# Other places for the twelve stages of a head in a hand-braided order, and for two of its early streams

## The chip, the cores and the metric

One NeuronCore of a Trainium2 chip runs the whole program. The metric is the device time of one launch in microseconds (us). TensorE is called PE here, VectorE DVE, ScalarE ACT, GpSimd POOL and SyncE SP, which issues all DMAs.

## What is computed

Four blocks run one after the other on x of shape (2, 1024, 256), all in f32, each on a layernorm of x and each added to x: a gated delta-rule attention with 16 heads, a feed-forward block, a Mamba block, and the feed-forward block again. The change lies in the attention, whose core is:

```python
q, k, v = [short_conv(x @ W, conv) for ...]          # 4 taps, then silu, per head 128 wide
g = exp(-softplus(x @ Wfa @ Wfb + dt_bias) * exp(A_log))
beta = sigmoid(x @ Wb);  q, k = l2norm(q) * DK ** -0.5, l2norm(k)
def step(S, inp):                                     # over the 1024 positions
    S = S * gt[..., None]
    delta = (vt - einsum('bhk,bhkv->bhv', kt, S)) * bt[..., None]
    S = S + kt[..., None] * delta[:, :, None, :]
    return S, einsum('bhk,bhkv->bhv', qt, S)
o = o * rsqrt(mean(o * o, -1) + EPS) * norm_w * sigmoid(x @ Wga @ Wgb)
x = x + o @ Wo
```

## The kernel before

The scan is done in chunks of 64 positions. The unit of work is one head in one half of the sequence (512 positions, both batches at once): 32 units, called heads below. Each head passes through twelve stages: `conv(0)`, `conv(1)`, `conv(2)` (projection, four taps, silu, for k, q and v), `dots` (norms of k and q), `gating` (the decay g: softplus from Abs, Relu, Exp and Ln, then Exp), `turn_v`, `products` (six levels of products of k and R under the decay, in `bank3`), `inverse` (five products in `bank4` that invert the triangular part of each chunk, then two that join its halves), `turn_k`, `out_gate`, `state` (eight chunks in turn: prediction L567 and L576, solve L582, copy L1085, outer product L588, new state L841) and `output` (norm, transposes L611, product with Wo L620).

Each stage is written once per engine as a generator. Its `yield`s cut it into steps, and step k of a stage is the same step on PE, DVE, ACT and POOL. `braid` runs all generators of an engine in one order: next comes the step with the smallest place. A step's place is `100 * (g + lag) + at`, with lag and the list of `at` from the table `PLACES` (L38), one line for each stage in the order above. So a head starts every 100 units of place, some three heads are in flight, and the table sets the order of instructions on each of the four engines. Each engine works strictly in that order, and waits on semaphores where a value isn't there. SP's own order does not come from this table.

Banks 0 to 2 of PSUM are handed out in turn by `take` (PE) and `turn.next` (the readers), so each of these banks is free again when its reader is done, three takes later.

Two further streams are braided in with places of their own, `EARLY_AT` (L87): the first feed-forward tile (L1444 ff., `first_tensor` and its likes), which runs from about head 18 to head 27, and `front(0)`, the projections and convolutions of the first Mamba unit, which lies beside the last two heads. When all is done the engines meet at `all_over`, and the tail of the kernel (Mamba scan, feed-forward tiles) begins. The tail is not touched.

ACT computes Exp, Ln, Silu and Tanh from tables. The kernel asks for a set of tables by name in two stages: `SILU_TANH` ahead of the silu of k (L929, `conv(0)`, last step), `LN_EXP` in `dots` (L947, step 3). Where a function is used while the set in place doesn't hold it, the compiler adds an `ACT_TABLE_LOAD` at that line. The steps of ACT that matter here, with their lines: `gating` step 3 is Exp L981 and Ln L983, its step 5 is Exp L987; `dots` step 3 is L947 to L956; `inverse` copies its products to UM in L1022; `output` step 5 is Ln L1106 and Exp L1108, step 6 the eight scalings L1113; the last step of each `conv` is the silu L935.

Of the kernel before, what the change touches and what calls it, by code (L numbers as in the profile page):

```python
# [35 lines left out]
TILES = NB * T // SEG  # L36
UNITS = NB * NSEG
PLACES = [  # L38
# [15 lines left out]
]  # L54
FRONT_STEPS, FFN_STEPS = 44, 26
FRONT_AT = [
# [29 lines left out]
]  # L86
EARLY_AT = [  # L87
# [8 lines left out]
]  # L96
LN_EXP, SILU_TANH = "natural_log_exp_and_others", "silu_and_others"

# [2343 lines left out]
```

## Time and profile before

| | |
|---|---|
| median of 3 runs | 2460.5 us (2458.12 to 2461.63) |
| profiled execution | 2458.12 us, span 2456.3 us |
| mean granted TensorE clock | 0.965 of full |
| busy: PE / DVE / ACT / POOL | 89% / 78% / 68% / 52% |
| attention, up to its last products | to about 1771 us of the span |
| tail | from about 1776 us |

The busy share is an average over parts with different limits. In the attention the work repeats with each head, so one head's stretch, read engine by engine in order of time, shows what bounds it. "Idle before" in a row is how long the engine stood still ahead of it, and the arrow names what it waited for.

### The profile page before, as it was taken

The page shows a single profiled execution, that of the slowest core. Times are in us where ns is not written, and L with a number is a line of the kernel's source. Part 1 is how long each engine was busy: PE and PEld are TensorE (multiplying, and loading weights), DVE is VectorE, ACT ScalarE, POOL GpSimd, SP SyncE. Part 2 cuts the span into 40 slices and gives each one's busy share as a digit, 9 for nine tenths or more (in the row PEclk, how much of TensorE's full clock was granted, in tenths as well). Part 3 has the DMA queues.
Part 4 walks back from the last instruction along what each step waited for, and adds up shares of the span by engine and source line. Part 5 has one row for each costly group of instructions (what it writes and reads, how often), then busy time and mean ns, then how long its engine had stood idle before and what let it go on. Part 6 is the DMA issues. An engine that isn't in the chain of part 4 may idle for free.

```text
span 2456.3 us, 82995 instructions
## 1 busy us (share of the span) xinstructions
PE 2180.3 (89%) x36016; PEld 1264.4 (51%) x36016; DVE 1921.8 (78%) x3028; ACT 1672.0 (68%) x3550; POOL 1278.0 (52%) x1008
## 2 busy tenths in 40 slices
PE   6689999999999999999999999998788787888777
PEld 3356666666666666666665566665333232323223
DVE  3778888898888788887887788886368788898981
ACT  2668778777878787776776777876556677655522
POOL 0455555554565445543444445543057678867850
PEclk8899999999999999999999999999889999999889
DMA  1000000000000000000000000000171332525400
GB/s 60 23 10 14 14 14 25 14 14 14 25 14 13 14 24 13 20 20 20 20 23 27 27 13 14 14 8 27 51 186 35 94 83 66 133 52 121 103 9 9
DMA packets 49819, 90.80 MB, mean 37 GB/s; under 512 B 7980, under 2 KB 17964, under 8 KB 48944
## 3 DMA queue, kind: packets, MB, share of 16 engines
q1 hardware_dynamic: 49456, 85.50, 13.2%
q8 instruction: 285, 4.67, 0.8%
q14 instruction: 78, 0.64, 0.1%
HBM read 74.71 MB, written 10.76 MB: 35 GB/s over the span
## 4 chain that ended last, share of the span: by engine, by line
PE 57%; DVE 19%; issue 10%; POOL 6%; ACT 6%; DMA 1%; SPq 1%; POOLq 0%; DVEq 0%; ACTq 0%
PE bank L383 8%; PE bank L487 6%; DVE cv L669 5%; PE bank L454 5%; PE bank L620 4%; PE pair L588 4%; PE pair L567 3%; DVE bank L1852 3%; PE pair L582 3%; POOL dBu L2220 3%; PE bank L595 2%; DVE R L760 2%; PE bank L576 2%; PE bank L547 2%; PE bank L423 2%
## 5 line engine op out<-in xcount | busy, mean ns | idle before, releaser
L669 DVE SCALAR_TENSOR_TENSOR cv<-raw,taps,cv 128x1024 f32<-128x1024 f32 x288 | 375.3, 1312 | 20.6 <-ACT cv L923 19.2
L383 PE MATMUL bank<-xn,W 128*128 128x512 f32 x768 | 372.1, 609 | 0.9 <-ACT cv L923 0.9
L2220 POOL TENSOR_TENSOR dBu<-dtu_wide,Bn 128x1024 f32<-128x1024 f32 x128 | 301.6, 2372 | 48.1 <-DVE bank L1852 26.5
L1181 POOL TENSOR_TENSOR R<-kq,gate 128x1024 f32<-128x1024 f32 x32 | 76.7, 2398 | 427.7 <-PE bank L595 408.6
L1204 POOL TENSOR_TENSOR kq<-kq,tot 128x512 f32<-128x512 f32 x128 | 197.5, 1543 | 165.1 <-PE bank L454 165.1
L2106 ACT ACTIVATE bank<-dt_wide,m_A 128x512 f32<-128x512 f32 x256 | 172.5, 687 | 109.4 <-DVE hc L1860 72.3
L383 PEld LDWEIGHTS bank<-xn,W 128*128 128x128 f32 x768 | 136.8, 194 | 121.9 <-issue 119.9
L1206 POOL TENSOR_TENSOR R<-R,tot 128x512 f32<-128x512 f32 x128 | 199.5, 1559 | 0.0
L1085 ACT ACTIVATE vT<-pair 128x128 f32<-128x128 f32 x256 | 70.1, 274 | 147.6 <-PE pair L582 145.4
L922 ACT ACTIVATE raw<-bank 128x512 f32<-128x512 f32 x192 | 115.3, 600 | 78.3 <-PE bank L383 76.3
L454 PE MATMUL bank<-R,kq 128*32 128x64 f32 (+1 forms) x10240 | 134.5, 204 | 25.4 <-DVE DG L769 9.1
L487 PE MATMUL bank<-UM,Et 32*32 32x32 f32 (+1 forms) x8192 | 135.1, 211 | 22.8 <-issue 13.5
L454 PEld LDWEIGHTS bank<-R,kq 128*32 128x32 f32 x10240 | 115.9, 111 | 71.6 <-issue 51.3
L487 PEld LDWEIGHTS bank<-UM,Et 32*32 32x32 f32 x8192 | 114.4, 105 | 65.9 <-DVE Et L800 33.5
L841 DVE SCALAR_TENSOR_TENSOR Sx<-S,tot_chunk,pair 128x128 f32<-128x128 f32 x256 | 76.5, 340 | 86.5 <-PE pair L588 86.4
L588 PEld LDWEIGHTS pair<-vT,kT 64*128 64x128 f32 x1024 | 78.0, 186 | 111.5 <-issue 50.0
L1852 DVE TENSOR_TENSOR_SCAN bank<-bank,dBu 128x512 f32<-128x512 f32 x96 | 115.4, 1220 | 21.8 <-ACT bank L2106 21.3
L923 ACT ACTIVATE cv<-bank,taps 128x512 f32<-128x512 f32 x192 | 131.9, 687 | 0.0
L620 PE MATMUL bank<-tg,WO 128*128 128x512 f32 x256 | 131.7, 619 | 0.0
L588 PE MATMUL pair<-vT,kT 64*128 64x128 f32 x1024 | 127.2, 324 | 2.2 <-ACT vT L1085 2.2
L1852 DVE TENSOR_TENSOR_SCAN bank<-bank,carry,dBu 128x512 f32<-128x512 f32 x96 | 120.6, 1278 | 9.2 <-ACT bank L2106 9.2
L1627 PE MATMUL bank<-hc,sel 128*32 128x512 f32 x344 | 76.2, 676 | 55.2 <-POOL hc L2237 30.7
(297 smaller groups left out, 5593.0 us busy)
## 6 DMA issues: line engine op xcount, KB each, us to landing
dt_wide<-ssm_wide SPq DMA_DIRECT2D x60, 256.0 KB, 4.8
dtu_wide<-ssm_wide SPq DMA_DIRECT2D x60, 256.0 KB, 7.9
W<-in_head_w SPq DMA_DIRECT2D x32, 448.0 KB, 4.1
WO<-in_out_w SPq DMA_DIRECT2D x32, 192.0 KB, 2.4
ssm_wide<-hfa SPq DMA_DIRECT2D x8, 512.0 KB, 2.8
ssm_wide<-vc SPq DMA_DIRECT2D x8, 512.0 KB, 2.9
Bn<-ssm_rows SPq DMA_DIRECT2D x64, 64.0 KB, 4.3
Cn<-ssm_rows SPq DMA_DIRECT2D x64, 64.0 KB, 3.4
```

What stands on the lines that cost most here:

```text
L383: m = pe.matmul(psum[bank][:, :], w[:, (kind * KT + k) * P:(kind * KT + k + 1) * P], xn[:, k, b, cols], start=k == 0, stop=k == KT - 1)
L454: m = pe.matmul(o, block(kL[s], c, b, u), r)
L487: m = pe.matmul(out(quad(w), c), lhsT[quad(w), c, :], rhs(quad(w), c))
L588: m = pe.matmul(outer[:, b, :], kT[rows_of(b), c, :], vT[s][rows_of(b), c, :])
L620: pe.matmul(psum[bank][:, :], WO[s][:, (k + 1) * P:(k + 2) * P], tg[s][:, 4 * hh:4 * hh + 4, :].rearrange("p c n -> p (c n)")).then_inc(wo ...
L669: dve.scalar_tensor_tensor(cv[m % 2][:, :, :], raw[m % 2][:, :, i:i + SEG], taps[:, h, KQV[n], i:i + 1], cv[m % 2][:, :, :], MUL, ADD).the ...
L923: act.activation(cv[m % 2][:, b, :], psum[bank][:, :], ACT.Copy, scale=taps[:, h, KQV[n], KC - 1:KC]).then_inc(conv_seed.sem)
L1204: pool.tensor_tensor(Lv[:, :, 0, :], Lv[:, :, 0, :], spread(two[:, :, 1], 2, half), MUL).then_inc(up_l.sem)
L1206: pool.tensor_tensor(Rv[:, 1, :, 1, :], Rv[:, 1, :, 1, :], spread(two[:, :, 0], 2, half), MUL).then_inc(level.sem)
L1852: dve.tensor_tensor_scan(kept, h[:, :], dBu[p % AHEAD][:, jj, :], carry[:, b, i:i + 1] if seg else 0.0, MUL, ADD).then_inc(h_set.sem)
L2106: act.activation(psum[A_BANKS[at % NA]][:, :], dt_wide[n % 2][:, q, :], ACT.Exp, scale=m_A[:, i:i + 1]).then_inc(dA_set.sem)
L2220: pool.tensor_tensor(dBu[at % AHEAD][:, :, :], dtu_wide[n % 2][:, half * DT2:(half + 1) * DT2, :], spread(Bn[sg][:, :], 1, DT2), MUL).then ...
```

## The change

All twelve lines of `PLACES` and both lists of `EARLY_AT` get other numbers, two stages also another lag. No instruction's arithmetic, tile or semaphore changes. Two lines stand for the table (the first is `dots`, the second `gating`):

```diff
 PLACES = [
...
-    (0, [58.48, 58.48, 58.67, 58.67, 69.4]),
-    (0, [21.21, 53.55, 69.98, 72.31, 76.63, 76.63, 143.97]),
...
+    (0, [74.71, 74.71, 79.64, 83.32, 95.03]),
+    (0, [22.53, 62.02, 72.22, 72.22, 82.18, 88.37, 184.62]),
...
 EARLY_AT = [
...
-    [3238.73, 3250.29, 3250.29, 3251.72, 3253.25, 3259.14, 3263.0, 3270.96, 3270.96, 3283.25, 3294.7, 3304.84,
...
+    [3304.54, 3313.78, 3314.16, 3324.46, 3324.46, 3325.73, 3326.13, 3327.26, 3327.74, 3332.99, 3335.97, 3335.97,
...
```

The order that follows differs on PE, DVE and ACT; on POOL only one instruction of `front(0)` stands elsewhere.

First place: ACT, from the copy of the third inverse product (L1022, 128x512) of one head on, while the next head's gate is computed. Before:

```order
L1022 ACTIVATE UM<-bank 128x512
L947 ACT_TABLE_LOAD
L951 ACTIVATE knorm<-norms,biases 128x8
L955 ACTIVATE bs<-knorm 128x8
L956 ACTIVATE knorm<-knorm 128x8
L1085 ACTIVATE vT<-pair 128x128
L1022 ACTIVATE UM<-bank 128x512
L981 ACTIVATE sq<-sq 128x1024
L983 ACTIVATE sq<-sq,biases 128x1024
L1022 ACTIVATE UM<-bank 128x256
L1052 ACTIVATE kT<-bank 128x512
L1011 ACTIVATE BZ<-bank 32x256 x2
```

Now, in the same stretch:

```order
L1022 ACTIVATE UM<-bank 128x512
L1085 ACTIVATE vT<-pair 128x128
L981 ACT_TABLE_LOAD
L981 ACTIVATE sq<-sq 128x1024
L983 ACT_TABLE_LOAD
L983 ACTIVATE sq<-sq,biases 128x1024
L1022 ACTIVATE UM<-bank 128x256
L947 ACT_TABLE_LOAD
L951 ACTIVATE knorm<-norms,biases 128x8
L955 ACTIVATE bs<-knorm 128x8
L956 ACTIVATE knorm<-knorm 128x8
L1085 ACTIVATE vT<-pair 128x128
```

The asked-for set (L947) moved behind the gate's Exp and Ln. The set in place there is still that of the silu, so each of the two gets a table load of its own. In the whole program ACT's order holds 135 table loads before and 210 now: 32 each at L981 and L983, 11 more around the first feed-forward tile.

Second place: ACT, from the statistics of one head's output (L1106) on, at the first chunk of the next head's state. Before:

```order
L1106 ACTIVATE rstd_o<-osum,biases 128x8
L1108 ACTIVATE rstd_o<-rstd_o 128x8
L1052 ACTIVATE kT<-bank 128x512
L1085 ACTIVATE vT<-pair 128x128
L935 ACT_TABLE_LOAD
L935 ACTIVATE vc<-cv 128x2x8x64
```

Now:

```order
L1106 ACTIVATE rstd_o<-osum,biases 128x8
L1108 ACTIVATE rstd_o<-rstd_o 128x8
L935 ACT_TABLE_LOAD
L935 ACTIVATE vc<-cv 128x2x8x64
L1052 ACTIVATE kT<-bank 128x512
L1085 ACTIVATE vT<-pair 128x128
L1113 ACTIVATE cen<-cen,rstd_o 128x128 x8
```

The copies kT and vT, for which PE's outer product of the first chunk waits, moved behind the silu of v and its table load.

Third place: PE, from the second level of `products` (bank3, 32x16x2) on, over the second chunk of the state. Before:

```order
L454 MATMUL bank<-R,kq 32x16x2 x32
L567 MATMUL pair<-Sx,R 64x128 x2
L576 MATMUL bank<-Sx,R 64x128 x2
L435 MATMUL bank<-eye,vc 128x128 x4
L582 MATMUL pair<-vT,Yd 128x128
L435 MATMUL bank<-eye,vc 128x128 x4
L423 MATMUL bank<-hfa,W 128x512
L588 MATMUL pair<-vT,kT 128x128 x2
```

Now:

```order
L454 MATMUL bank<-R,kq 32x16x2 x32
L567 MATMUL pair<-Sx,R 64x128 x2
L576 MATMUL bank<-Sx,R 64x128 x2
L611 MATMUL bank<-eye,cen 128x128 x4
L435 MATMUL bank<-eye,vc 128x128 x4
L582 MATMUL pair<-vT,Yd 128x128
L547 MATMUL bank<-WO,hga 128x128 x4
L423 MATMUL bank<-hfa,W 128x512
L588 MATMUL pair<-vT,kT 128x128 x2
```

The transpose L611 of the scaled output, which reads what ACT's L1113 wrote, now comes one chunk earlier.

## Rows read from the trace of the kernel before

**Rows 1.** Busy time by stretch: start:end, length, engines, granted clock, DMA share, GB/s.

```profile
200.00:800.00 600.00, 579.08 (x13150) 388.63 (x13148) 514.83 (x914) 475.87 (x1099) 327.65 (x311) 1.00 0.05 16
1200.00:1400.00 200.00, 190.59 (x3925) 122.27 (x3928) 158.38 (x280) 141.29 (x321) 89.50 (x79) 1.00 0.07 19
1661.00:1665.00 4.00, 3.66 (x74) 3.05 (x74) 2.72 (x6) 1.01 (x4) 3.19 (x4) 0.61 0.50 122
```

**Rows 2.** PE in order of time, L475, once in each head: start us, us.

```profile
500.29 1.09 PE L475 MATMUL bank<-R,kq 128*32 128x64 f32 x32
...
548.42 1.09 PE L475 MATMUL bank<-R,kq 128*32 128x64 f32 x32
```

**Rows 3.** ACT groups over the whole span: busy us, mean ns, idle before.

```profile
L947 ACT ACT_TABLE_LOAD x32 | 41.1, 1283 | 0.6
```

**Rows 4.** ACT in order of time, inside the head that starts at 500.29.

```profile
511.22 0.30 ACT L951 ACTIVATE knorm<-norms,biases 128x8 f32<-128x8 f32 x1 [0.91 <-DVE norms L693]
...
512.13 0.59 ACT L1022 ACTIVATE UM<-bank 128x512 f32<-128x512 f32 x1
512.61 1.06 ACT L981 ACTIVATE sq<-sq 128x1024 f32<-128x1024 f32 x1
...
514.75 0.38 ACT L1022 ACTIVATE UM<-bank 128x256 f32<-128x256 f32 x1
...
517.14 1.15 ACT L987 ACTIVATE gate<-gate,neg_a 128x1024 f32<-128x1024 f32 x1
...
520.98 0.28 ACT L1099 ACTIVATE cen<-bank 128x128 f32<-128x128 f32 x1
...
525.20 0.60 ACT L1052 ACTIVATE kT<-bank 128x512 f32<-128x512 f32 x1 [0.70 <-PE bank L529]
...
525.98 1.28 ACT L935 ACT_TABLE_LOAD   x1
527.28 1.06 ACT L935 ACTIVATE vc<-cv 128x1024 f32<-128x1024 f32 x1
...
530.41 2.43 ACT L1113 ACTIVATE cen<-cen,rstd_o 128x128 f32<-128x128 f32 x8
```

**Rows 5.** PE in order of time, the same head.

```profile
506.90 0.49 PE L588 MATMUL pair<-vT,kT 64*128 64x128 f32 x4
...
509.63 0.26 PE L407 MATMUL bank<-kq 128*32 128x32 f32 x4 [0.66 <-issue]
...
510.40 1.10 PE L487 MATMUL bank<-UM,Et 32*32 32x64 f32 x64
...
515.33 0.75 PE L487 MATMUL bank<-Et,UM 32*32 32x32 f32 x64
...
520.20 1.88 PE L383 MATMUL bank<-xn,W 128*128 128x512 f32 x4
...
523.48 1.10 PE L454 MATMUL bank<-R,kq 128*32 128x64 f32 x64
...
527.04 0.49 PE L588 MATMUL pair<-vT,kT 64*128 64x128 f32 x4
527.97 0.77 PE L454 MATMUL bank<-R,kq 128*32 128x32 f32 x64 [0.44 <-DVE DG L769]
...
529.25 0.66 PE L435 MATMUL bank<-eye,vc 128*128 128x128 f32 x4
```

**Rows 6.** PE in order of time, where its clock fell, and near the attention's end.

```profile
1661.33 0.44 PE L576 MATMUL bank<-S,R 128*64 128x128 f32 x4 [0.58 <-DVE cen L857]
1661.70 1.81 PE L454 MATMUL bank<-R,kq 128*32 128x64 f32 x64
...
1736.85 4.86 PE L1601 MATMUL bank<-xn,w_x 128*33 128x512 f32 x7 [2.89 <-ACT xn L2034]
```

**Rows 7.** ACT in order of time, Ln then Exp of front(0) without a set asked for.

```profile
1690.30 1.28 ACT L1986 ACT_TABLE_LOAD   x1
...
1692.30 1.28 ACT L1988 ACT_TABLE_LOAD   x1
```

40 rows, old and new, of tables (EARLY_AT, PLACES) are left out of this document.

## The prediction

> **What bounds the kernel now.** I read the busy shares first (in the table of the section on the profile): PE leads with 89%, then DVE 78%, ACT 68%. They are averages, so the second view is the busy time by stretch [rows 1]. From 200 to 800 us PE is busy 579.1 of 600 us at the full granted clock (1.00, the 2.4 GHz level), DVE 514.8, ACT 475.9. So PE is the bound there, and idle for 20.9 us only. ACT has 124 us of idle time, but a sum doesn't say where it lies. The third view gives the time of a head, by an instruction that comes once in each [rows 2]: 548.42 - 500.29 = 48.1 us. The stretch then holds 600 / 48.1 = 12.5 heads, and PE idles 1.7 us in a head. From the first of 32 heads to the last are 31 such steps. The fourth view is ACT's own order inside a head [rows 4], and here lies the point of this case. From L951 at 511.22 to L1099 at 520.98 ACT's instructions stand end to end, in the trace as in the copied rows (the omitted ones fill the spaces), and the next gap is the 0.70 us ahead of 525.20. The copy at 514.75 ends at 515.13, and PE's fifth inverse product, which reads it, starts at 515.33 [rows 5]. ACT is just in time there, with nothing in hand.
>
> **What the change does, part by part.** PE, DVE and POOL get the same instructions in another order. ACT gets 75 more: a table load at L981 and one at L983 in each of 32 heads, and 11 around the first feed-forward tile. One load is 1.283 us [rows 3], together 75 x 1.283 = 96 us, or 2.57 us in each head. ACT's work in a head goes from 475.9 / 12.5 = 38.1 us to 40.7 us, 85% of 48.1. As a total that would be hidden. But both loads stand in the full stretch.
>
> First place. I set t = 0 where the copy of the third inverse product (L1022, 128x512) ends and PE starts the fourth. ACT then has one vT copy 0.2 us, L981 and L983 514.75 - 512.61 = 2.14, the two loads 2.57, and the next UM copy 0.38 [rows 3, 4]: 5.3 us. In the same time PE has the fourth inverse product, 1.0, and then exactly what stands before between 506.90 and 510.40 (L588, L404, L407 with an issue gap of 0.66, L567, L576), 3.5 [rows 5]: 4.5 us. Its next product reads the copy, so it waits 5.3 - 4.5 = 0.8 us. In a head without the issue gap, 1.5 us.
>
> Second place. From 5.3 on ACT has the load of L947 1.28, the three small ones and a vT copy 512.13 - 511.22 = 0.91, then L987 to L1037 520.98 - 517.14 less the vT copy now ahead = 3.67, and the four squares L1099 1.14: 12.3. The L922 behind them reads the projection L383. In the old order L383 ends 520.20 + 1.88 - 515.33 = 6.75 us after the fifth inverse product's start [rows 5]; the new one has half a `turn_v` (0.5) in between, so it ends at 5.3 + 7.25 = 12.55. ACT goes on at 12.6 with L922 to L1108; these and the squares fill 520.98 to 524.50, so 3.52 - 1.14 = 2.4 us, to 15.0. Now come the load and the silu of v, 1.30 + 1.09, to 17.4, and only then kT and vT, 525.98 - 525.20 = 0.78, to 18.2. PE reaches the outer product L588 of the first chunk 527.04 - 515.33 = 11.7 plus 0.5 after 5.3, at 17.5. It waits 0.7 us. Before, kT and vT stood ahead of the load, and L588 did not wait.
>
> Third place. L1113 follows with 2.43 us [rows 4], to 20.6. PE has after 18.2 L588 0.42 and then L454, L567, L576, 529.25 - 527.97 = 1.28 [rows 5], and stands at the moved L611 at 19.9: 0.7 us. Before, L611 came a chunk later.
>
> Ahead of the first place ACT's copies for the third and fourth inverse product now queue behind the silu of q with L922 and L923, and behind L1011, L1013, L974 and L976, which were moved there. I estimate 0.2 and 0.4 us; nothing in the rows shows such a queue, and it lies between 0 and 1.5.
>
> Sum in a head: 0.6 + 0.8 + 0.7 + 0.7 = 2.8 us. What goes away: the 0.44 us ahead of the second product, a wait for DVE's L769 [rows 5], is covered by PE's lateness, and some 0.2 us of smaller ones. Net 2.8 - 0.6 = 2.2 us, 31 x 2.2 = 68 us. Bounds of this term: below, 1.0 us in a head (the first place and little else), 31 us; above, the whole 2.57 us of loads and the second and third place, 3.9 us, 121 us.
>
> The other moves I cost at nothing. The products are spaced more evenly on PE. `turn_k` moved by 38 places, steps of `gating` and `turn_v` by up to 80, each still well ahead of its reader. If that cover fails, PE waits for a bank by some tenths in a head, inside the bounds.
>
> The two early streams. Around the first feed-forward tile PE is idle 9.4 us of 200 [rows 1]; with steps moved and 14 us of loads on ACT this can win or lose a part of that, -10 to +15 us over its length; I take 0. The first step of `front(0)` goes from place 3238.73 to 3304.54, and its projections (L1580, L1591) stand in one lump ahead of chunk four of the last head, no longer beside chunks zero to three. Before, PE waits 2.89 us for the silu behind them [rows 6]. I take 4 us more, between -3 and 12.
>
> The sum is made against the profiled execution: 2458.1 + 68 + 4 = 2530 us. That execution is 2.4 us under the median of the runs shown, so the forecast is 2532 us.
>
> **A page on the loads.** Ln and then Exp with no set asked for take a load each, 2.0 us from load to load [rows 7]. The Trainium skill (ScalarE: Activation LUTs, section "Table sets: the hidden batching unit") says to batch activations by set and that one set holds both exp and ln. By that rule the new order, which asks for the set only behind the pair, is the wrong way round; the trace agrees. The same page (section "What ACT_TABLE_LOAD costs") adds a drain of about 1380 ns, some 2.66 us for a switch. By an estimate from it the two loads would be 5.3 us in a head and the time some 2617 us. Here the silu at 527.28 starts 1.30 us after its load at 525.98 [rows 4], and no drain is seen.
>
> **Rivals.**
> - *The granted clock falls in each head.* Behind a gap of 0.58 us (and two shorter waits ahead of it) the clock stood at 0.61 on average from 1661 to 1665 [rows 1, 6], and L454 took 1.81 us where it takes 1.10 at the full clock [rows 5]. With the instructions behind it that is about 1.3 us for a fall. PE's new waits come in two pairs, 0.66 and 0.8, 0.7 and 0.7, much like those. One fall in a head is 31 x 1.3 = 40 us, 2572 us; two are 2612. Against it: the clock stays at 1.00 through the gaps of 0.66 and 0.44 us that are there now.
> - *ACT makes up for most of it.* ACT idles 10 us in a head outside the full stretch; it may come early to the first place, and one lateness may hide the next. Then a head costs 1.0 us more: 2460.5 + 31 + 4 = 2495 us. For it: each of my waits is under a us, the size of the errors of such a walk.
> - *The loads are hidden and the new spacing wins.* The place is the fifth inverse product: if PE comes to it 5.3 us or more after ACT's third copy, nothing waits there, and the even spacing can take away up to PE's 1.7 us of idle time in a head. Half of that is 31 x 0.85 = 26 us: 2435 us. It decides for faster only if the second and third place cost nothing either. ACT's total of 40.7 us in 48.1 allows it; its full stretch speaks against it.
> - *The drain of the page*, which the silu's row [rows 4] contradicts.
>
> **How the numbers follow.** The forecast 2532 us gets 0.53, the falling clock 0.16, the small loss near 2495 us 0.17, the win 0.08, no change within 0.2% (4.9 us, about what a measurement of this kernel can tell from none) 0.04, and the drain 0.02. Slower is 0.53 + 0.16 + 0.17 + 0.02 = 0.88. The bounds of the terms give 2460.5 + 31 - 13 = 2478 to 2460.5 + 121 + 27 = 2608; I take 2475 to 2600, which leaves out the win, no change, the upper part of the falling clock and the drain.
>
> **What would show it.** Right: 32 loads each at L981 and L983; 50.3 us from L475 to L475 near 500; ACT without a gap from the fourth inverse product's copy to L1113; PE waiting for ACT's UM copy ahead of the fifth inverse product by 0.8 us, for kT or vT at L588 of the first chunk by 0.7, for L1113 at L611 by 0.7. Wrong: a head of 48 us or less (the loads are hidden); a granted clock under 0.95 between 200 and 800 (the clock's case); PE waiting for POOL or DVE in place of ACT (another chain than mine); or an end of the attention that comes later than the heads explain (`front(0)` mis-sized).

## The result, and where the time is in the new profile

| | before | after |
|---|---|---|
| median | 2459.3 us (4 runs, 2455.89 to 2461.63) | 2525.1 us (4 runs, 2520.38 to 2527.91) |
| profiled execution, span | 2458.12, 2456.3 us | 2524.74, 2522.9 us |
| mean granted TensorE clock | 0.965 | 0.959 |

The ratio of after to before is 1.0267 (95% interval 1.0246 to 1.0287). The forecast was 2532 us. The total hides errors of opposite sign, which the experiments below bring out.

First the page of after: busy time by engine, and the chain that ended last, by engine.

```profile
PE 2184.5 (87%) x36016; PEld 1269.6 (50%) x36016; DVE 1933.8 (77%) x3028; ACT 1773.7 (70%) x3625; POOL 1226.5 (49%) x1008
...
PE 42%; ACT 22%; DVE 17%; issue 13%; POOL 5%; SPq 1%; DMA 1%; POOLq 0%; DVEq 0%; ACTq 0%
```

And the same chain line of before:

```profile
PE 57%; DVE 19%; issue 10%; POOL 6%; ACT 6%; DMA 1%; SPq 1%; POOLq 0%; DVEq 0%; ACTq 0%
```

PE is still the busiest engine, yet ACT's share of the chain went from 6% to 22%: PE now waits for ACT. The busy shares alone (ACT 70%) would not have told that.

The busy time by stretch of after; the line answers to the first of [rows 1]:

```profile
200.00:800.00 600.00, 556.81 (x12649) 373.23 (x12646) 492.10 (x879) 486.06 (x1075) 286.69 (x295) 0.99 0.05 16
```

PE idles 43.2 us of 600 where it idled 20.9. To see where the 66.6 us of span went, I took the starts of L475, which comes once in each of the 32 heads, and of L1498, with which the tail begins, from PE's timeline of both:

| stretch | before | after | difference |
|---|---|---|---|
| start to the first L475 | 108.1 | 110.7 | +2.6 |
| heads 0 to 14 | 683.9 | 712.5 | +28.5 (2.04 a head) |
| heads 14 to 18 | 208.1 | 209.7 | +1.6 (0.40 a head) |
| heads 18 to 27, with the feed-forward tile | 488.4 | 503.2 | +14.8 (1.65 a head) |
| heads 27 to 31 | 197.1 | 204.7 | +7.6 (1.9 a head) |
| last L475 to the tail's first L1498 | 90.8 | 103.4 | +12.6 |
| tail | 680.0 | 678.8 | -1.2 |

"Heads 0 to 14" is the time from the start of L475 in the first head to its start in the 15th. So the 31 head steps cost 52.6 us, not 68, and the end of the attention 12.6 us, not 4. The first line need not be the change: over the kernels of this document that stretch takes 108.1 to 112.4 us. Within the nine heads beside the tile the difference of a single head goes from -4.5 to +14.1 us, so only their sum is read.

The waits of PE from 260 to 790 us (us in total, times, longest us). Before, in that stretch:

```profile
PE bank L487 <- issue: 7.4, 9, 1.0
...
PE bank L454 <- DVE DG L769: 2.2, 5, 0.4
```

After:

```profile
PE bank L487 <- ACT UM L1022: 9.5, 19, 1.6
PE pair L588 <- ACT vT L1085: 8.5, 10, 0.9
...
PE bank L611 <- ACT cen L1113: 5.6, 10, 0.6
PE bank L487 <- issue: 3.6, 3, 1.6
```

The three places of the forecast are there, and no fourth. L454's wait for DVE is gone, hidden by PE's lateness; before, it came in every other head only. Over 530 / 50.9 = 10.4 heads the three are 0.91, 0.82 and 0.54 us in a head. The first figure holds two waits of L487, 0.21 us ahead of the fourth inverse product and 0.7 ahead of the fifth.

One head of after on PE, in order of time (start us, us, what; idle before and its releaser in brackets); it answers to [rows 2, 5]:

```profile
568.01 1.09 PE L475 MATMUL bank<-R,kq 128*32 128x64 f32 x32
...
578.31 1.10 PE L487 MATMUL bank<-UM,Et 32*32 32x64 f32 x64 [0.21 <-ACT UM L1022]
...
581.64 0.33 PE L404 MATMUL bank<-kq 128*32 128x64 f32 x9 [0.90 <-issue]
...
583.67 0.59 PE L487 MATMUL bank<-Et,UM 32*32 32x32 f32 x46 [0.50 <-ACT UM L1022]
...
597.40 0.49 PE L588 MATMUL pair<-vT,kT 64*128 64x128 f32 x4 [0.85 <-ACT vT L1085]
...
599.82 0.63 PE L611 MATMUL bank<-eye,cen 128*128 128x128 f32 x4 [0.56 <-ACT cen L1113]
...
618.74 1.09 PE L475 MATMUL bank<-R,kq 128*32 128x64 f32 x32
```

ACT in the same head; it answers to [rows 4]:

```profile
577.57 0.60 ACT L1022 ACTIVATE UM<-bank 128x512 f32<-128x512 f32 x1
...
578.44 1.28 ACT L981 ACT_TABLE_LOAD   x1
579.73 1.06 ACT L981 ACTIVATE sq<-sq 128x1024 f32<-128x1024 f32 x1
...
583.16 0.36 ACT L1022 ACTIVATE UM<-bank 128x256 f32<-128x256 f32 x1
...
585.85 0.28 ACT L1085 ACTIVATE vT<-pair 128x128 f32<-128x128 f32 x1 [0.38 <-PE pair L582]
...
590.10 0.28 ACT L1099 ACTIVATE cen<-bank 128x128 f32<-128x128 f32 x1 [0.57 <-PE bank L595]
...
591.82 0.60 ACT L922 ACTIVATE raw<-bank 128x512 f32<-128x512 f32 x1 [0.46 <-PE bank L383]
...
594.21 1.28 ACT L935 ACT_TABLE_LOAD   x1
...
596.59 0.60 ACT L1052 ACTIVATE kT<-bank 128x512 f32<-128x512 f32 x1
597.08 0.27 ACT L1085 ACTIVATE vT<-pair 128x128 f32<-128x128 f32 x1
597.24 2.44 ACT L1113 ACTIVATE cen<-cen,rstd_o 128x128 f32<-128x128 f32 x8
```

The first place reads as forecast. From the end of ACT's third copy, 577.57 + 0.60 = 578.17, to the end of the one that PE wants, 583.16 + 0.36 = 583.52, are 5.35 us. But look at the brackets behind it: 0.38 us in which ACT waits for PE's L582, 0.57 us for its L595, and 0.46 us for its L383. The forecast had ACT without a gap from the one place to the next. Where ACT waits for PE, a delay of ACT's own is not handed on. The second place is in the rows too: the load and the silu of v take the time from 594.21 to 596.59, and only then come kT and vT.

### The profile page after: what moved, and what is told of

Same layout as the page of the kernel before. It is cut to its first block, busy times and chain, and to the rows that moved or that the text cites. A ratio compares the mean times of both kernels' runs of the same rounds, so it can differ in the third digit from the quotient of the medians.

```text
span 2522.9 us, 83070 instructions
## 1 busy us (share of the span) xinstructions
PE 2184.5 (87%) x36016; PEld 1269.6 (50%) x36016; DVE 1933.8 (77%) x3028; ACT 1773.7 (70%) x3625; POOL 1226.5 (49%) x1008
## 4 chain that ended last, share of the span: by engine, by line
PE 42%; ACT 22%; DVE 17%; issue 13%; POOL 5%; SPq 1%; DMA 1%; POOLq 0%; DVEq 0%; ACTq 0%
PE bank L383 7%; DVE cv L669 4%; PE bank L620 4%; DVE bank L1852 3%; PE bank L595 2%; POOL dBu L2220 2%; PE pair L588 2%; ACT cen L1113 2%; PE bank L454 2%; PE bank L487 2%; ACT UM L1022 2%; PE pair L582 2%; PE pair L567 2%; PE bank L547 2%; PE pair L1518 1%
## 5 line engine op out<-in xcount | busy, mean ns | idle before, releaser
L669 DVE SCALAR_TENSOR_TENSOR cv<-raw,taps,cv 128x1024 f32<-128x1024 f32 x288 | 378.9, 1315 | 19.6 <-ACT cv L923 19.2
L383 PE MATMUL bank<-xn,W 128*128 128x512 f32 x768 | 370.3, 606 | 0.4 <-ACT gate L976 0.4
L1204 POOL TENSOR_TENSOR kq<-kq,tot 128x512 f32<-128x512 f32 x128 | 230.0, 1797 | 204.6 <-PE bank L454 204.6
L2106 ACT ACTIVATE bank<-dt_wide,m_A 128x512 f32<-128x512 f32 x256 | 172.5, 687 | 110.7 <-DVE hc L1860 72.3
L383 PEld LDWEIGHTS bank<-xn,W 128*128 128x128 f32 x768 | 134.1, 194 | 104.7 <-issue 104.0
L588 PEld LDWEIGHTS pair<-vT,kT 64*128 64x128 f32 x1024 | 78.3, 187 | 166.4 <-ACT vT L1085 107.9
L588 PE MATMUL pair<-vT,kT 64*128 64x128 f32 x1024 | 128.0, 327 | 32.1 <-ACT vT L1085 32.1
L1206 POOL TENSOR_TENSOR R<-R,tot 128x512 f32<-128x512 f32 x128 | 155.1, 1212 | 0.0
L487 PEld LDWEIGHTS bank<-UM,Et 32*32 32x32 f32 x8192 | 114.8, 106 | 73.6 <-DVE Et L800 63.6
L454 PE MATMUL bank<-R,kq 128*32 128x64 f32 (+1 forms) x10240 | 134.5, 204 | 18.1 <-POOL R L1181 9.4
L454 PEld LDWEIGHTS bank<-R,kq 128*32 128x32 f32 x10240 | 115.1, 111 | 63.5 <-issue 52.8
L487 PE MATMUL bank<-UM,Et 32*32 32x32 f32 (+1 forms) x8192 | 132.8, 212 | 14.8 <-ACT UM L1022 9.6
L620 PE MATMUL bank<-tg,WO 128*128 128x512 f32 x256 | 136.2, 637 | 1.1 <-issue 1.1
L923 ACT ACTIVATE cv<-bank,taps 128x512 f32<-128x512 f32 x192 | 130.8, 681 | 0.0
L876 DVE TENSOR_TENSOR xT<-xT,bank 128x512 f32<-128x512 f32 x128 | 87.1, 684 | 52.9 <-PE bank L620 52.2
```

Of the source, the lines that this page charges most:

```text
L383: m = pe.matmul(psum[bank][:, :], w[:, (kind * KT + k) * P:(kind * KT + k + 1) * P], xn[:, k, b, cols], start=k == 0, stop=k == KT - 1)
L454: m = pe.matmul(o, block(kL[s], c, b, u), r)
L487: m = pe.matmul(out(quad(w), c), lhsT[quad(w), c, :], rhs(quad(w), c))
L588: m = pe.matmul(outer[:, b, :], kT[rows_of(b), c, :], vT[s][rows_of(b), c, :])
L620: pe.matmul(psum[bank][:, :], WO[s][:, (k + 1) * P:(k + 2) * P], tg[s][:, 4 * hh:4 * hh + 4, :].rearrange("p c n -> p (c n)")).then_inc(wo ...
L669: dve.scalar_tensor_tensor(cv[m % 2][:, :, :], raw[m % 2][:, :, i:i + SEG], taps[:, h, KQV[n], i:i + 1], cv[m % 2][:, :, :], MUL, ADD).the ...
```

## The experiments

Each is made from before or from after, as named. A ratio is against runs of before on the same chip. "Heads" is the time from the first to the 15th L475 (683.9 us before, 712.5 after).

**Are the table loads the cause?** One load asked for in front of the gate's Exp, none in `dots`, so a head has as many loads as before (beside the feed-forward tile three heads have two more, at L950 and L954):

```diff
 (after, dots)
-                act.preload_act_table_set(LN_EXP)
 (after, gating step 3)
+                act.preload_act_table_set(LN_EXP)
                 act.wait_ge(*gz_set.at(g, 1))
```

> The kernel after with LN_EXP asked for ahead of the gate's Exp (gating step 3) and no longer in dots, so that each head has one load there in place of three. Places and the order of all other instructions are as after. If the loads in ACT's full stretch are the cause, ACT is 2.57 us earlier in each head and the three waits of PE (0.50 us ahead of the fifth inverse product, 0.85 at L588, 0.56 at L611) go: 1.9 to 2.1 us a head, the time falls from 2525 to some 2462 to 2470 us. If the new order costs by itself and the loads only happen to be there, it stays above 2500 us.

Measured: 2513.0 us, ratio 1.021 (1.018 to 1.024), heads 701.7 us. PE's waits in the same window:

```profile
PE pair L588 <- ACT vT L1085: 9.4, 11, 0.9
...
PE bank L611 <- ACT cen L1113: 5.6, 10, 0.6
PE bank L487 <- ACT UM L1022: 3.1, 13, 0.4
```

My theory fell here. Taking the loads out brings back 12 us by the medians, 14 by the ratios (0.0057 x 2459), 17.8 in the 31 head steps of the trace, and not 55 or more. The wait at the first place shrinks from 9.5 to 3.1 us as it should. Those at the second and third place stay as they were, though the walk had made them out of lateness handed down from the first.

**What do loads cost in the old order?** Before, with a needless load asked for in front of both the gate's Exp and its Ln, then (the second kernel) with the upper one of these two lines alone:

```diff
 (before, gating step 3)
+                act.preload_act_table_set(LN_EXP)
                 act.activation(soft_z[:, :, :], soft_z[:, :, :], ACT.Exp, scale=-1.0).then_inc(sp_exp.sem)
                 act.wait_ge(*sp_exp.at(g))
+                act.preload_act_table_set(LN_EXP)
                 act.activation(soft_z[:, :, :], soft_z[:, :, :], ACT.Ln, bias=ONE).then_inc(sp_log.sem)
```

> The kernel before with two needless loads of LN_EXP put in front of L981 and L983, where the kernel after has its two. Its places are untouched. If ACT has nothing in hand in that stretch whatever the order, PE waits ahead of the fifth inverse product and at L518 or L588: 1.5 to 2.3 us a head, 2459 + 45 to 70 = 2505 to 2530 us. If the loads only hurt in the new order, where the silu of v stands ahead of kT and vT, the old order hides most of them: under 2485 us.

Measured: 2573.0 us, ratio 1.0456 (1.0416 to 1.0495), heads 730.5 us. More than either theory said without the clock. Its granted clock from 200 to 800 us is 0.97, and PE's rows show why:

```profile
547.40 1.08 PE L487 MATMUL bank<-Et,UM 32*32 32x32 f32 x64 [2.56 <-ACT UM L1024]
...
548.99 3.62 PE L620 MATMUL bank<-tg,WO 128*128 128x512 f32 x4
```

The four products of L620 take 1.88 us at the full clock and 3.62 here: the 1.2 GHz level, behind a wait of 2.56 us. The wait is the two loads' 2.57 us in full, since before had nothing in hand there. A slow L620 (2.6 us or more) stands in 24 of 30 heads of this trace, and of 30 in before only in the last.

> The kernel before with one needless load, ahead of L981. With two, PE waited 2.56 us ahead of the fifth inverse product and the clock fell behind it, 3.5 us a head in all. One load makes ACT half as late, a wait of 1.3 us. If the granted clock falls again it costs 1.3 + 1.2 us a head, 2535 us; if it holds, 1.3 less the 0.3 to 0.5 us of smaller waits that it covers, 31 x 0.9 = 28, 2490 us.

Measured: 2492.9 us, ratio 1.0121 (1.0091 to 1.0151). PE's wait is the one load's length in most heads (0.7 to 1.3 us in this window), and of 31 L620 only that of the last head is slow, as before:

```profile
PE bank L487 <- ACT UM L1023: 12.7, 11, 1.3
```

One load is 31 x 1.28 = 40 us of ACT and cost some 31; the second cost 80. In the 31 head steps of the traces the first costs 37.9 us (1577.4 before, 1615.3 here) and the second 71.9 (1687.2 with both). A load's own length is 40 of that; the other 32 us of the second are the clock's, for the 24 slow L620 above are 30 us longer than at the full clock.

**Does ACT's total matter?** Before, without the load that it asks for ahead of the silu of k. That is 1.283 us less for ACT in each head, since the set in place there already serves:

```diff
 (before, conv(0), last step)
-                    if n == 0:
-                        act.preload_act_table_set(SILU_TANH)
```

> The kernel before without the asked-for load of SILU_TANH at L929. The set is in place there already since the silu of v, so ACT does 31 loads less, 40 us of work. ACT stands idle around that place (it waits for PE's projection just ahead of it), so if only the place of a load decides, nothing is gained: within 5 us of 2460. If ACT's total counts, as one load more cost 30 us elsewhere, it wins 15 to 30 us.

Measured: 2461.8 us, ratio 1.0012 (1.0000 to 1.0024). 31 loads fewer, and nothing gained. ACT's busy time from 200 to 800 us fell from 475.9 to 452.5 us, of which the loads of its 12.3 heads are 12.3 x 1.283 = 16.

A load costs 31 us or nothing, by its place.

**The second place.** In after, the silu of v moved back behind kT and vT (L1113 still follows it). Only ACT's order changes:

```diff
 (after, conv(2))
-    (0, [38.69, 42.88, 57.55, 60.32, 73.5, 108.98]),
+    (0, [38.69, 42.88, 57.55, 60.32, 73.5, 113.2]),
```

> The kernel after with the last place of conv(2) at 113.2 in place of 108.98: on ACT the silu of v and its table load move behind the copies kT and vT of the first chunk (as before the change), nothing moves on the other engines. If each wait of PE is its own cost, the 0.85 us at L588 go, 31 x 0.85 = 26 us: 2499 us. If ACT's full stretch is one queue whose end (L1113) sets the time, the wait only moves from L588 to L611, which then has about 1.4 us: within 6 us of 2525.

Measured: 2564.7 us, ratio 1.0404 (1.0372 to 1.0436), slower than after by 40 us by the medians and 34 by the ratios. Both theories missed. L588 no longer waits, but L611's wait goes from 0.6 up to 1.9 us (first PE, then ACT ahead of it):

```profile
513.06 1.05 PE L611 MATMUL bank<-eye,cen 128*128 128x128 f32 x4 [1.92 <-ACT cen L1113]
...
515.18 1.70 PE L547 MATMUL bank<-WO,hga 128*128 128x128 f32 x8
```

```profile
507.44 0.60 ACT L1052 ACTIVATE kT<-bank 128x512 f32<-128x512 f32 x1 [0.46 <-PE bank L529]
```

Load, silu, copies and L1113 are the same sum in either order, and PE now reaches L611 sooner by the 0.85 us that it is spared at L588. That alone makes 0.56 + 0.85 = 1.4 us. The other half a microsecond is ACT's: with kT first, it stands 0.46 us waiting for PE's L529, a time that after fills with the load. So the order of after costs PE a wait and spares ACT one. L547 takes 1.06 us in after (at 600.95) and 1.70 here: the clock fell again, to 0.96 on average from 200 to 800 us. Ahead of the last head a slow L547 (1.4 us or more) stands in 13 heads and a slow L620 in 9, against 2 and 4 in after. A wait that is taken from one place turned up, longer, at the next one.

The same place from the other side: before, with the silu of v ahead of kT and vT as after has it.

```diff
 (before, conv(2))
-    (0, [44.17, 48.73, 51.29, 52.49, 78.61, 113.62]),
+    (0, [44.17, 48.73, 51.29, 52.49, 78.61, 111.2]),
```

> The kernel before with the last place of conv(2) at 111.2 in place of 113.62: on ACT the silu of v and its load come ahead of kT and vT of the first chunk, as in after. Nothing moves on the other engines, no load is added. If the second place costs by itself, PE waits 0.9 us or more at L588 of the first chunk, less the 0.44 us ahead of the second product that it covers: 0.5 to 1.1 us a head, 2476 to 2495 us. If it needs the two loads ahead of it, the time stays at 2460.

Measured: 2474.5 us, ratio 1.0065 (1.0045 to 1.0085), heads 694.2 us:

```profile
PE pair L588 <- ACT vT L1085: 7.8, 11, 0.9
```

There is no added load in it and no lateness from a place before, and the longest wait at L588 is that of after, 0.9 us. The second place stands on its own: about 16 us.

**The third place.** In after, the step with L611 moved back:

```diff
 (after, output)
-    ... 101.88, 108.24, 113.62, 117.16, 125.29, 125.77, ...
+    ... 101.88, 108.24, 113.62, 122.0, 125.29, 125.77, ...
```

> The kernel after with step 7 of output (PE's first L611) from 117.16 to 122.0 alone, some 1.3 us later in PE's order. The wait there is 0.56 us a head and should be gone: 31 x 0.56 = 17 us, 2508 us, if PE is the bound behind it. If PE only meets its next wait earlier, the time stays at 2525.

Measured: 2514.3 us, ratio 1.0212 (1.0181 to 1.0243), 11 us faster than after, 13 by the ratios. L611's wait is gone from the list, the others stay at 9.2 (L487) and 8.5 us (L588). The third place is worth 11 to 13 us, less than the 17 expected.

Then the second and third place together, with the loads kept, and with one load:

> The kernel after with two places moved: the silu of v behind kT and vT (113.2), and step 7 of output (PE's first L611) from 117.16 to 122.0, behind the solve L582 and L547 of the second chunk, some 1.3 us later. The loads stay. The silu alone made L611 wait 1.9 us and the clock fall. If the place of both against each other is what costs, the wait at L588 (0.85) is gone and that at L611 is about 0.6, the clock holds: 0.8 us a head less than after, about 2500 us. If the silu's move hurts in another way, it stays above 2540.

> The same two moves, and one load of LN_EXP ahead of the gate's Exp in place of three. If the costs of the three places add up (0.4 us a head for the loads by the run with one load, 0.8 for the two moves), 2525 - 13 - 25 = 2487 us. If the places are the whole of the change's cost, it goes on down to 2460 to 2470.

Measured: 2525.0 us (1.0265, 1.0238 to 1.0293), no gain at all on after, and 2505.7 us (1.0178, 1.0155 to 1.0200). A row of the second; the first has the same wait, 11.5 us in ten times:

```profile
542.35 0.65 PE L611 MATMUL bank<-eye,cen 128*128 128x128 f32 x4 [1.15 <-ACT cv L923]
```

L611 no longer waits for its input but for a bank of the ring. The bank's reader L923 stands behind L1113 in ACT's order, so part of the 2.4 us of L1113 came back as a wait for the bank. The clock has a share in this pair as well: a slow L620 stands in 11 of 30 heads of the first kernel and in 3 of 30 of the second, against 4 of 31 in after.

Last, `output`'s steps 6 to 9 moved together, so that L1113 (step 6) goes behind that reader too, with one load and with the loads kept:

```diff
 (after, output; with conv(2)'s last place at 113.2)
-    ... 108.24, 113.62, 117.16, 125.29, 125.77, 169.08, ...
+    ... 108.24, 120.5, 125.1, 126.0, 131.0, 169.08, ...
```

> The kernel after with the places of before's pattern at the start of the state: silu of v behind kT and vT (113.2), the scalings L1113 behind the second chunk's copy (120.5), both L611 a chunk later (125.1, 126.0), and one load of LN_EXP in place of three. In the run with only silu and first L611 moved, L611 took over a bank whose reader, L923, stood behind L1113 on ACT, and waited 1.15 us. Here L1113 is behind L923. If the waits of PE on ACT (0.85 and 0.56 us a head) are what the new places cost, 2525 - 13 - 43 = 2469 us, and the 13 us of front(0) are most of what is left over 2460. If the spacing of products or other places also cost, it stays above 2485.

> The same places, but the three loads of after kept. Their cost is then measured where PE does not wait for ACT at the state's start: if the costs are separate, 13 us more than with one load, 2482 us. If ACT has less in hand once PE is no longer held up there, as in the old order, where two loads cost 108 us, it is 25 us or more above the other.

Measured: 2503.8 us (1.0168, 1.0141 to 1.0194) and 2525.0 us (1.0265, 1.0236 to 1.0295). With all three places mended, a kernel with one load is still 1.7% behind before. Its waits:

```profile
PE pair L567 <- DVE S L841: 4.6, 10, 0.5
PE pair L582 <- DVE vT L836: 3.5, 10, 0.4
```

Nothing of L588 and L611 is left, and waits for DVE inside the state's chain, which are not in the list of before, have come up at 0.8 us in a head. The loads are worth 21 us between these two kernels and 19 between the two above; both figures hold falls of the clock (slow L620 in 4 of 30 heads here with one load, in 9 with the loads kept).

**The end.** Before, with only the second list of `EARLY_AT` (that of `front(0)`) from after:

```diff
 (before, EARLY_AT[1])
-    [3238.73, 3250.29, 3250.29, 3251.72, 3253.25, 3259.14, ...
+    [3304.54, 3313.78, 3314.16, 3324.46, 3324.46, 3325.73, ...
```

> The kernel before with the places of front(0) (the second list of EARLY_AT) from after; all else as before. The end of the attention, from the last head's L475 to the first instruction of the tail, took 90.8 us before and 103.4 us after. If the later front(0) is the cause of these 12.6 us, the time rises by 9 to 13 us, to 2468 to 2472. If it is the two loads and the new places of the last head, it stays within 4 us of 2459.

Measured: 2478.5 us, ratio 1.0059 (1.0036 to 1.0082). The heads take 683.6 us, as before. From the last L475 to the tail are 104.4 us, against 90.8 before and 103.4 in after: the whole loss lies there. Its rows on PE (the lines stand six lower, L1574 is L1580):

```profile
1732.19 7.04 PE L1574 MATMUL bank<-raw,xn 128*128 128x512 f32 x16
1739.07 7.03 PE L1585 MATMUL bank<-raw,xn 128*128 128x512 f32 x16
1750.10 4.90 PE L1595 MATMUL bank<-xn,w_x 128*33 128x512 f32 x8 [3.41 <-ACT xn L2028]
```

The same in after:

```profile
1769.33 0.66 PE L588 MATMUL pair<-vT,kT 64*128 64x128 f32 x4 [3.37 <-ACT vT L1085]
...
1781.33 0.49 PE L588 MATMUL pair<-vT,kT 64*128 64x128 f32 x4 [1.11 <-ACT vT L1085]
...
1788.10 0.49 PE L588 MATMUL pair<-vT,kT 64*128 64x128 f32 x4 [1.34 <-ACT vT L1085]
1789.52 7.07 PE L1580 MATMUL bank<-raw,xn 128*128 128x512 f32 x16
1796.42 7.03 PE L1591 MATMUL bank<-raw,xn 128*128 128x512 f32 x16
```

In both, 14 us of projections stand in one lump in the last head's chain of chunks, where before they lay in pieces between chunks zero to three. In after those chunks now pay 3.37, 1.11 and 1.34 us for vT with nothing beside them; before, no wait at L588 of the last head is over 0.4 us. With the list alone the three largest there are 1.33, 0.63 and 0.42 us. So the list makes the loss, but how the 12.6 and 13.6 us divide among the waits is not shown.

No kernel here beats before.

## Why the forecast came out, and which of its steps did not

**Sum.** 2532 against 2525 us, 7 apart, from +68 and +4 where the trace has +55.2 (2.6 to the first L475 and 52.6) and +12.6. The first was 13 too high, the second 9 too low. ACT's order at three places was the cause forecast, and the waits stand there; how the three hang together was not as forecast. The 0.6 us that were to go away were too many: the 0.44 us ahead of the second product stand in every other head only, 2.2 us in the 11 heads from 260 to 790, or 0.2 a head.

**First place, held.** 0.8 us with an issue gap of 0.66 ahead of it and 1.5 without one. The head shown has a gap of 0.90 and a wait of 0.50, the same 1.4 together; heads without a gap wait 1.63, and heads with a gap of 1.4 or more don't wait. Ahead of it I had forecast 0.6 us, and the trace has the 0.21 at 578.31: mis-sized.

**Second and third place: the sizes held, the reason fell.** 0.7 and 0.7 were expected, 0.85 and 0.56 came in the head shown. But the walk carried ACT's lateness without a break from the first place on ("ACT without a gap from the fourth inverse product's copy to L1113"). The gaps of 0.38, 0.57 and 0.46 us deny it, and so do the kernel with one load, which keeps both waits, and before with the silu moved, which gets the second wait without any load. They come from the local order alone: load and silu, 2.4 us, ahead of kT and vT; L611 ahead of where ACT has L1113 done. The head's sum came near by this luck. A reader who had used the walk to mend the kernel by its loads would have hoped for most of 68 us and got 12 to 14.

**Heads 14 to 27, mis-sized.** I charged all 31 heads 2.2 us. The first 14 took 2.04, the last four 1.9. The nine beside the feed-forward tile took 1.65, 5 us in all under their charge, and the four ahead of them 0.40, 7 us under it. Together that is most of the error of the head term. The forecast allowed -10 for the tile and took 0. PE's largest group of idle time in heads 14 to 26, before (790 to 1440 us):

```profile
PE bank L487 <- issue: 10.5, 13, 1.3
```

After (823 to 1483 us):

```profile
PE pair L588 <- ACT vT L1085: 7.5, 9, 0.9
PE bank L487 <- ACT UM L1022: 6.4, 13, 1.6
...
PE bank L611 <- ACT cen L1113: 5.0, 10, 0.6
PE bank L487 <- issue: 4.6, 3, 1.6
```

The three waits come to 18.9 us in 660, less than in the stretch ahead (23.6 in 530), and PE's issue gaps of all lines fell from 19.2 to 15.0 us. In head 17 the waits at L588 and L611 are absent, since the tile's L1449, 1.88 us at 1008.55, stands in front of L588 on PE. In heads 14 to 16, where PE has no product of the tile, both waits are there in full, and PE's issue gaps fell from 6.5 to 4.5 us; why these heads cost so little stays open. It is not only this order: before with one load more pays 1.28 us a head in the first 14 and 0.29 in heads 14 to 18.

**The end, mis-sized.** 4 us was taken, up to 12 allowed, 12.6 came, and 13.6 with that list alone. The step that failed was to price the move by the one wait for the silu [rows 6]: that is 2.75 us in after, hardly changed. What changed is the last head's chain, which has no such work beside it once the projections stand in a lump. That the list is the cause is shown by its own kernel; this way of it is read from the rows.

**The falling clock, given 0.16.** As the case of every head it didn't come: the mean from 200 to 800 us is 0.99. But it is there. PE's rows of two heads of after, alike in their wait:

```profile
281.29 1.00 PE L487 MATMUL bank<-Et,UM 32*32 32x32 f32 x64 [1.63 <-ACT UM L1022]
...
282.55 1.88 PE L620 MATMUL bank<-tg,WO 128*128 128x512 f32 x4
...
737.37 1.02 PE L487 MATMUL bank<-Et,UM 32*32 32x32 f32 x64 [1.64 <-ACT UM L1022]
...
738.64 3.57 PE L620 MATMUL bank<-tg,WO 128*128 128x512 f32 x4
```

and the busy time by stretch around the second, with the granted clock behind the engines:

```profile
736.00:745.00 9.00, 7.57 (x119) 4.52 (x120) 6.05 (x11) 6.82 (x15) 0.11 (x1) 0.81 0.21 68
```

A slow L620 stands in 4 of 31 heads of after and a slow L547 in 2 more, neither in before ahead of the last head. Only two of the four stand behind a wait of 1.63 us for ACT; the other two (687.03, 1554.01) stand behind issue gaps of 1.59 and 1.34 us. By an estimate of 9 x (1 - 0.81) = 1.7 us for each fall, the six are up to 10 us of the 55, which I had in another case and not in the forecast's own sum.

**The other rivals.** ACT made up for nothing of the first place. The new spacing won nothing that shows: in the kernel with one load and all places mended heads 0 to 14 are still 697.5 us long against 683.9. A drain did not show: L981's load at 578.44 is followed by its activation at 579.73, 1.29 us later. The Trainium skill (ScalarE: Activation LUTs, section "What ACT_TABLE_LOAD costs") puts a switch at some 2.66 us; here the trace disagrees, with 1.28 us for a load and nothing behind it, and the measured 2525 us is far under the 2617 of that rule. The same page's advice to batch by set (section "Table sets: the hidden batching unit") holds in its direction: asking for the common set ahead of the pair was worth 12 to 21 us in three comparisons.

**The account of the 66 us.** By single edits: the loads 12 to 18, the second place 15 to 16 (measured in the old order), the third 11 to 13, `front(0)` 14. By the 95% intervals of the ratios each of the differences between two mended kernels is good to some 9 us, those against before to 5 or 6. They are not strictly additive, as the pairs above show, and leave some 5 to 15 us. Part of that may be the falls of the clock, part the heads' new spacing, which the waits for DVE at L567 and L582 show once the rest is gone; how much, stays open. No run has the new `PLACES` without the new lists, or the new list of the feed-forward tile alone, so what that list does by itself is not shown.

## To carry to other kernels

In an order written out by hand, charge a moved instruction at the place where its engine and the reader meet next, and start the walk anew at each point where the two wait for each other: lateness does not cross a gap of the engine that was late. A wait that is moved away tends to come back at the next meeting, through the value or through a bank of a ring whose reader is queued behind the moved work; list the next two meetings before calling it a gain. And the same 1.28 us in each head was worth 31 us or nothing by where it stood, so an engine's total says little.

## What the runs showed of the chip

- TensorE's clock. Behind waits of 0.7 to 1.5 us at L487 in each head L620 ran at the full clock in 30 of 31 heads (the last is slow before too); behind waits of 1.63 us it ran at full in three heads (282.55, 382.19, 839.96) and at 1.2 GHz in two (738.64, 1277.92); where the waits were mostly 2.56 us, at 1.2 GHz for some or all of its time in 24 of 30. A second load of 1.28 us in each head cost 80 us where the first cost 31, and the slow L620 are 30 us of that.
- An `ACT_TABLE_LOAD` took 1.283 us in every place, also where the set asked for was the one in place already, and the next activation started 1.29 us after the load's start.
- PE's issue gaps of some 0.4 to 2 us inside the 32-wide products (L404, L407, L487), one to three in most heads and not always at the same one, decide how much of a wait is seen: a gap of 0.90 and a wait of 0.50, a gap of 1.38 (at 633.5) and no wait, or none and 1.63. Nothing in the traces says what makes them.
